# Routed experts' gate weights: turned in float32 and spread through DRAM for all but the first three pairs; expert gates turned one step later

## The edit

The routed pairs after the first three of batch 0 no longer use `pe_select`. Their weights are turned in float32 (`pe_rt`, now also for m = 2 and 3, with m = 2 in PSUM bank 3), written to DRAM rows by `sp_rows` and read back by `sp_spread` into the ring; `weigh` multiplies from SBUF there. Batch 0 of block 2 does both (`dve_split`, then `dve_rt`); batch 1 drops `dve_split`. The gating of batch 1 starts after step 3 and not 4, its later parts come at steps 4 and 5 and not 6 and 7, its turn at 6 and not 8. In block 1 `pe_rt` comes one step later for both batches. In the attentions' last unit but for the drain, ScalarE copies the turned probabilities of unit n-3 before the exponentials of unit n-1.

```diff
--- before.py
+++ after.py
@@ -144,7 +144,7 @@
     RW3 = sb("RW3", [P, 2, TPB, 96], BF16)
     left = sb("left", [P, TPB, NE])
     RT = sb("RT", [NE, B, SEQ])
-    r_rows = nc.dram_tensor("r_rows", (B * NE, SEQ), F32).ap()
+    r_rows = nc.dram_tensor("r_rows", (2 * B * NE, SEQ), F32).ap()
     q1 = sb("q1", [64, SEQ])
     k1 = sb("k1", [64, SEQ])
     v1 = sb("v1", [P, TPB, 64])
@@ -820,9 +820,11 @@
                 if 3 <= i < n + 3:
                     pe_pv(eng, *us[i - 3])
             if kind == "act":
+                if i == n - 1:
+                    act_pt(eng, *us[i - 2])
                 if 0 <= i < n:
                     act_exp(eng, *us[i], half=0)
-                if 2 <= i < n + 2:
+                if 2 <= i < n + 2 and i != n - 1:
                     act_pt(eng, *us[i - 2])
                 if layers == [2] and 2 <= i + 2 < TILES:
                     act_q(eng, 2, i + 2)
@@ -847,8 +849,8 @@
     def nothing(eng, l, t):
         pass
 
-    GATE = {(1, 0): dict(norm=22, logits=24, a=(24, 25, 26), exp=26, b=(27,), turn=28),
-            (1, 1): dict(norm=0, logits=4, a=(4, 5, 6), exp=6, b=(7,), turn=8)}
+    GATE = {(1, 0): dict(norm=22, logits=24, a=(24, 25, 26), exp=26, b=(27,), turn=29),
+            (1, 1): dict(norm=0, logits=4, a=(4, 5, 6), exp=6, b=(7,), turn=9)}
 
     def gate(eng, kind, l, b, i):
 
@@ -1000,25 +1002,36 @@
 
 
 
+    def rt_bank(m):
+        return bank[3 if m == 2 else 6][0:NE, :]
+
     def pe_rt(pe, m):
         pe.wait_ge(S["rw"], m + 1)
-        bank6(pe, "rt_sb", m + 1)
+        if m != 2:
+            bank6(pe, "rt_sb", m + 1)
         for i in range(TPB):
-            mm = pe.transpose(bank[6][0:NE, i * P:(i + 1) * P], RW[m][:, i, :], ident)
+            mm = pe.transpose(rt_bank(m)[:, i * P:(i + 1) * P], RW[m % 2][:, i, :], ident)
         mm.then_inc(S["rt_psum"], 1)
 
     def act_rt(act, m):
         act.wait_ge(S["rt_psum"], m + 1)
-        act.activation(RT[:, m, :], bank[6][0:NE, :], ACT.Copy).then_inc(S["rt_sb"], 1)
+        if m >= 2:
+            act.wait_ge(out_r, 16 * (m - 1))
+        act.activation(RT[:, m % 2, :], rt_bank(m), ACT.Copy).then_inc(S["rt_sb"], 1)
+
+    def dve_rt(dve, m):
+        dve.wait_ge(S["rt_psum"], m + 1)
+        dve.wait_ge(out_r, 16 * (m - 1))
+        dve.tensor_copy(RT[:, m % 2, :], rt_bank(m)).then_inc(S["rt_sb"], 1)
 
     spread = [VOM[0][:, i // 3, 4 + 4 * (i % 3):8 + 4 * (i % 3), :].rearrange("p h c -> p (h c)") for i in range(6)]
 
+    def sp_rows(sp, m):
+        sp.wait_ge(S["rt_sb"], m + 1)
+        sp.dma_start(r_rows[NE * m:NE * (m + 1), :], RT[:, m % 2, :]).then_inc(out_r, 16)
+        sp.wait_ge(out_r, 16 * (m + 1))
+
     def sp_spread(sp, r):
-        if r in (0, NE):
-            b = r // NE
-            sp.wait_ge(S["rt_sb"], b + 1)
-            sp.dma_start(r_rows[NE * b:NE * (b + 1), :], RT[:, b, :]).then_inc(out_r, 16)
-            sp.wait_ge(out_r, 16 * (b + 1))
         if r >= 6:
             sp.wait_ge(S["ys_ready"], r - 5)
         if r < OUT1:
@@ -1028,8 +1041,12 @@
                 at = 2 * (r - OUT1) + h
                 sp.dma_start(spread[r % 6][64 * h:64 * h + 64, :], r_rows[at:at + 1, :].to_broadcast([64, SEQ])).then_inc(in_r[r % 6], 16)
 
+
+    def selected(r):
+        return R2 <= r < R2 + SELECTED
+
     def spread_count(r):
-        return sum(16 if k < OUT1 else 32 for k in range(r % 6, r + 1, 6))
+        return sum(16 if k < OUT1 else 32 for k in range(r % 6, r + 1, 6) if not selected(k))
 
 
     def dve_split(dve, m):
@@ -1128,6 +1145,8 @@
         pe.wait_ge(S["ys_ready"], r - 1)
         pe.matmul(rbank(r)[:, :], sel, T3[:, (t3 - 1) % 2, :], start=True, stop=True).then_inc(S["r_psum"], 1)
 
+    R2 = OUT1 + 16
+    SELECTED = 3
     A1_REST = 3
 
     def first2(eng, kind, o):
@@ -1410,13 +1429,14 @@
             last.then_inc(S["cnorm"], 1)
             dve.wait_ge(S["cnorm"], b + 1)
             dve.tensor_tensor(RW[b][:, :, :], gt[2][:, :, :], gt[3][:, :, :], ALU.subtract).then_inc(S["rw"], 1)
-            dve_split(dve, m)
+            if b == 0:
+                dve_split(dve, m)
+                dve_rt(dve, m)
 
     def act_gate2(act, b):
         act.wait_ge(S["gate"], 26 + 6 * b + 2)
         act.activation(gt[1][:, :, :], gt[0][:, :, :], ACT.Exp).then_inc(S["gate_act"], 1)
 
-    R2 = OUT1 + 16
     NUP = 9
 
 
@@ -1460,20 +1480,20 @@
                 act_y(eng, 2, 5 + n)
         if n == 0 and kind == "dve":
             dve_f_apply(eng, 2, 7)
-        if n == 4:
+        if n == 3:
             if kind == "pe":
                 pe_logits(eng, 2, 1)
             if kind == "dve":
                 dve_gate2a(eng, 1)
             if kind == "act":
                 act_gate2(eng, 1)
-        if n in (6, 7) and kind == "dve":
-            dve_gate2b(eng, 1, n - 6)
-        if n == 8:
+        if n in (4, 5) and kind == "dve":
+            dve_gate2b(eng, 1, n - 4)
+        if n == 6:
             if kind == "pe":
-                pe_rwT(eng, 3)
+                pe_rt(eng, 3)
             if kind == "act":
-                act_rwT(eng, 3)
+                act_rt(eng, 3)
         first3(eng, kind, *divmod(n, NUP))
 
 
@@ -1514,12 +1534,15 @@
 
         up(0)
         up(1)
+        pe_rt(pe, 2)
         pe_rwT(pe, 2)
         for n in range(NF2):
             if n + 2 < NF2:
                 up(n + 2)
             b, k = divmod(n + 1, NUP)
-            if k and n + 1 < NF2:
+            if k and n + 1 < NF2 and selected(r2(n + 1)):
+                if k == 2:
+                    pe.wait_ge(S["rt_sb"], 3)
                 pe_select(pe, r2(n + 1), sel2[:, k - 1, :], 1 + b)
             down(n)
             f2_side(pe, "pe", n)
@@ -1547,12 +1570,16 @@
 
     def dve_f2(dve):
         def weigh(n):
-            dve.wait_ge(S["r_psum"], r2(n) - R2 + 1)
+            r = r2(n)
+            if selected(r):
+                dve.wait_ge(S["r_psum"], r - R2 + 1)
+            else:
+                dve.wait_ge(in_r[r % 6], spread_count(r))
             dve.wait_ge(S["gelu_ready"], n + 1)
             if q2(n) >= 2:
                 q = q2(n) - 2
                 dve.wait_ge(S["o_psum"], 16 + NUP * (q // 8) + q % 8 + 2)
-            dve.tensor_tensor(ys[:, q2(n) % 2, :], up_out[n % 3], rbank(r2(n))[:, :], ALU.mult).then_inc(S["ys_ready"], 1)
+            dve.tensor_tensor(ys[:, q2(n) % 2, :], up_out[n % 3], rbank(r)[:, :] if selected(r) else spread[r % 6], ALU.mult).then_inc(S["ys_ready"], 1)
 
         for n in range(NF2):
             if (n + 1) % NUP:
@@ -2050,8 +2077,13 @@
             sp.wait_ge(S["g_psum"], 16)
             sp.wait_ge(S["vo_psum"], 16)
             load(2)
-            for r in range(OUT1 + 16):
-                sp_spread(sp, r)
+            for r in range(R2 + 16):
+                if r in (0, NE):
+                    sp_rows(sp, r // NE)
+                if r in (R2, R2 + 8):
+                    sp_rows(sp, 2 + (r - R2) // 8)
+                if not selected(r):
+                    sp_spread(sp, r)
             done = 0
             for upto in (TPB, TILES - 1, TILES):
                 sp.wait_ge(S["f3_upd"], upto)
```

## The computation

```python
# block 1: every expert's q, k, v, weighted by the gate rw of the token
rw = _gating(hidden_states, sim_matrix, gates)
q = jnp.einsum('bte,bted->btd', rw, jnp.einsum('btc,ecd->bted', hidden_states, q_proj))
...
mixed = attn[:, :, None, :] * rw[..., None]
return jnp.einsum('bted,edc->btc', mixed, o_proj)

# block 2: shared experts, and routed ones weighted by the gate
probs = jax.nn.softmax(xt @ router_w.T, axis=-1)
topk_p, topk_i = jax.lax.top_k(probs, TOP_K)
gate = jnp.zeros_like(probs).at[jnp.arange(xt.shape[0])[:, None], topk_i].add(topk_p)
up_r = jnp.einsum('th,reh->tre', xt, routed_up)
act = jax.nn.gelu(up_r, approximate=False) * gate[:, :, None]
routed = jnp.einsum('tre,rhe->th', act, routed_down)
```

## Where the time went without the edit

| | |
|---|---|
| time, median of 3 runs | 494.21 us (493.41 to 494.52) |
| the profiled execution's own time | 493.45 us |
| its span | 491.7 us |
| PE busy | 467.9 us (95%) |
| DVE busy | 336.6 us (68%) |
| ACT busy | 261.8 us (53%) |
| POOL busy | 106.1 us (22%) |
| chain that ended last | PE 83%, DVE 8%, ACT 3%, issue 3%, POOL 3% |
| granted TensorE clock | 0.999 of full speed |
| block 2's feed-forward part | 364 to 404 us of the span |

### One profiled run, no edit

How to read it: one execution, slowest core, us unless ns; L and a number is a source line. 1 busy time by engine, 2 the same in 40 slices (tenths; PEclk the granted TensorE clock), 3 DMA queues, 4 the chain that set the end, 5 groups by cost and what they waited for, 6 DMA issues and landing times.

```text
span 491.7 us, 10956 instructions
## 1 busy us (share of the span) xinstructions
PE 467.9 (95%) x3891; PEld 333.7 (68%) x3895; DVE 336.6 (68%) x934; ACT 261.8 (53%) x915; POOL 106.1 (22%) x231
## 2 busy tenths in 40 slices
PE   8999999999999999998999999997999998999976
PEld 4655688888888888886833344785967674666653
DVE  1555878888999888887764443677975556667633
ACT  3444787888877777766700122415865333444431
POOL 1000011111224222320020001034226011244332
PEclk9999999999999999999999999999999999999999
DMA  8910400000000000001354532340000000000000
GB/s 218 320 63 3 171 1 2 1 2 2 2 1 2 1 1 1 3 0 52 108 157 170 162 107 66 98 117 1 1 1 1 1 1 1 4 3 2 3 24 23
DMA packets 12886, 23.35 MB, mean 47 GB/s; under 512 B 2016, under 2 KB 5056, under 8 KB 12448
## 3 DMA queue, kind: packets, MB, share of 16 engines
q1 hardware_dynamic: 12432, 22.33, 14.6%
q10 hardware_dynamic: 400, 0.31, 0.2%
HBM read 22.05 MB, written 0.59 MB: 46 GB/s over the span
## 4 chain that ended last, share of the span: by engine, by line
PE 83%; DVE 8%; ACT 3%; issue 3%; POOL 3%; POOLq 0%; ACTq 0%; DVEq 0%
PE psum L598 14%; PE psum L668 11%; PE psum L648 6%; PE psum L1180 5%; PE psum L1597 3%; PE psum L1183 3%; PE psum L1511 3%; PE psum L669 3%; PE psum L1498 3%; PE psum L286 2%; PE psum L1360 2%; PE psum L309 2%; PE psum L1690 2%; PE psum L1733 2%; PE psum L323 2%
## 5 line engine op out<-in xcount | busy, mean ns | idle before, releaser
L623 ACT ACTIVATE E<-psum,nm 128x154 f32<-128x154 f32 x288 | 110.2, 394 | 49.2 <-DVE nm L613 26.2
L598 PE MATMUL psum<-G,xT 128*128 128x308 f32 x256 | 82.5, 428 | 0.0
L668 PE MATMUL psum<-VOM,PT 128*128 128x128 f32 x576 | 76.4, 275 | 0.5 <-DVE X L687 0.4
L668 PEld LDWEIGHTS psum<-VOM,PT 128*128 128x128 f32 x576 | 70.0, 192 | 1.0 <-DVE X L687 1.0
L623 ACT ACTIVATION_READ_ACCUMULATOR E<-psum,nm 128x1 f32 x288 | 60.1, 209 | 0.0
L635 DVE TENSOR_TENSOR NM<-E,rr 128x512 f32<-128x512 f32 x72 | 50.0, 694 | 2.5
L655 ACT ACTIVATE PT<-psum 128x640 f32<-128x640 f32 x72 | 50.5, 702 | 1.6 <-PE psum L649 1.6
L598 PEld LDWEIGHTS psum<-G,xT 128*128 128x128 f32 x256 | 41.8, 191 | 10.5 <-issue 5.8
L648 PE MATMUL psum<-cf_sb,NM 128*128 128x128 f32 x288 | 43.7, 274 | 3.8 <-ACT PT L655 2.3
L648 PEld LDWEIGHTS psum<-cf_sb,NM 128*128 128x128 f32 x288 | 34.0, 141 | 19.0 <-issue 9.1
L217 POOL TENSOR_SCALAR ve<-mv 128x1 f32<-128x1 f32 x40 | 8.8, 219 | 143.7 <-DVE mv L213 142.9
(11 more groups left out here) (274 smaller groups left out, 903.6 us busy)
## 6 DMA issues: line engine op xcount, KB each, us to landing
VOM<-r_rows SPq DMA_DIRECT2D x32, 256.0 KB, 3.6
VOM<-r_rows SPq DMA_DIRECT2D x32, 128.0 KB, 3.0
w_sb<-in_w SPq DMA_DIRECT2D x1, 2056.0 KB, 7.2
w_sb<-in_w SPq DMA_DIRECT2D x1, 1610.0 KB, 12.3
w_sb<-in_w SPq DMA_DIRECT2D x1, 1024.0 KB, 10.0
w_sb<-in_w SPq DMA_DIRECT2D x5, 192.0 KB, 7.2
w_sb<-in_w SPq DMA_DIRECT2D x3, 256.0 KB, 6.7
X<-in_x SPq DMA_DIRECT2D x1, 512.0 KB, 12.2
```

The costliest lines, as they stand in the source:

```text
L598: mm = pe.matmul(dst, lhs, G[l % 2][:, t // TPB, h:h + 2, :], start=True, stop=(l != 1))
L623: a = act.activation(E[:, u % 2, j, 0:KEYS], sview(u)[j // 2][:, (j % 2) * KEYS:(j % 2 + 1) * KEYS], ACT.Exp, bias=nm[:, u % 2, j:j + 1], ...
L668: pe.matmul(o, PT[:, u % 2, j, :], VOM[l % 2][:, t // TPB, 4 * g + j, :], start=(g == 0 and j == 0), stop=False)
```

## A guess before measuring

TensorE was taken to bound the kernel where the change acts, with slack on VectorE, ScalarE and the queue. Terms summed to 5.2 us, 4.8 kept, giving 489.4 us, range 487.6 to 492.0.

## On the chip

Run time went down by 1.1%.

The changed kernel takes 488.44 us (487.86 to 488.87, 4 runs) against 494.37 us (493.41 to 494.62, 4 runs) of the kernel before on the same chip: 5.9 us less, the ratio is 0.9892 with a 95% interval of 0.9880 to 0.9905. The forecast was 489.4 us, 487.6 to 492.0.

What follows compares the result with a forecast made beforehand.

Steps and rivals of the forecast that it cites:

- The turns: Block 1: the turns waited 1.9 and 0.6 us for VectorE's gate weights; one step later, 2.2 of 2.5 us come back.
- nothing behind needed the rows earlier: Block 1: after the turns move one step later, nothing behind needs their rows for some units.
- The selects: Block 2's routed steps, an unbroken TensorE run: thirteen of sixteen selects go, 13 x 0.22 = 2.9 us.
- wait of the second batch's turn: Block 2, batch 1: the turn stands behind earlier gating without the split, so its wait of 0.7 us goes.
- second turn of batch 0: Block 2, batch 0: a second turn is added, costing about 0.4 us on the path.
- stall at batch 1's first routed step: Block 2, batch 1: the rows arrive just when the first routed step needs its product; a stall of 0.5 us.
- VectorE's copy, stall at step 2: Block 2, batch 0: VectorE gains an extra copy of about 0.7 us before its normalizations; no stall was put for it.
- the way to the slower side: Block 2: late copy pushes VectorE's last normalization into GpSimd's long writes, batch 1's steps each wait; 496 us, slower 0.05.
- the way through DRAM: Block 2, batch 1: turn ends about 381.5 us; copy 0.6, write 1.6, read 3.3 us, in halves, end about 387.4.
- The wait for the split: Block 2, batch 1: the turn's wait of 0.7 us goes, as the earlier gating no longer has the split.
- ScalarE's order: Attention ends: earlier copy of probabilities takes about 0.4 of a 1.0 us wait in block 1, next to nothing in block 2.
- that allowance: Whole kernel: the sum of 5.2 us was cut to 4.8 for neighbours that end the waits anew.

## Review

### Why the prediction was right

**What made the kernel 5.9 us faster.** Two things in about equal parts, and two smaller ones. In block 1 TensorE, which is busy 95% of the span, stood 1.9 us and 0.6 us for gate weights that VectorE had not ready; with the turns (TensorE's transpositions of these weights) one step later it does not. Those two turns alone brought the kernel from 493.64 to 491.20 us, 2.03 us by the trace. In block 2 thirteen select matmuls of 0.22 us each left an unbroken run of TensorE; block 2's part alone (the weights by way of DRAM and the earlier gating, all else as before) brought 491.96 us, 1.84 us by the trace. ScalarE's earlier copy of the probabilities gives about 0.8 us by the trace. The rest is the clock: in about a third of the executions of kernels with the wait of 1.9 us the granted clock falls, in the trace that caught it right after that wait, and in none of the twelve without it.

Alone the three parts give 4.6 us by the traces. By the mean spans of the executions whose clock did not fall they give 2.1, 1.9 and 1.2 us, and the whole change gives 5.0 us (486.5 against 491.5), as its trace does beyond a scatter at the start. The other 0.9 us of the 5.9 are most likely falls: the clocks of the four timings of the kernel before beside the result are not on record, but three of them, 494.21, 494.52 and 494.62 us, lie where in all 30 later executions of this kernel only those with a fall lie (494.21 to 494.91; those without one 492.51 to 493.81).

**The turns.** The forecast was 2.2 us of the 2.5 us of waiting; the trace of the turns alone gives 2.03. Of the first wait 0.33 us came back as a wait for ScalarE's copy of the probabilities. That nothing behind needed the rows earlier held: the stages that read them did not grow. Not foreseen was that the longer wait also brings the clock down in about a third of the executions: with it, 21 of 59 had a mean clock of 0.997 or less, without it none of 12. This adds some 0.5 us to what the wait costs on the mean, and would account for the two turns alone gaining more by time (2.4 us) than by the trace: against the executions of the kernel before at full clock alone they gain 2.2 us.

**The selects.** The forecast was that 13 x 0.22 = 2.9 us come off the path. A routed step took 0.86 + 0.22 + 0.89 = 1.97 us of the chain before and takes 0.86 + 0.89 = 1.75 us after. No run took the selects away alone, but the steps of both traces show it directly, and the earlier gating alone brings only 0.23 us of the stage's gain.

**What was given back in block 2.** The forecast for the stage was 2.6 us (its terms add up to 2.7), and 1.97 us came. Counted from the starts of the same products in both traces, the terms are these; the measured ones add up to 1.9 us:

| term | forecast | measured |
|---|---|---|
| thirteen selects | -2.9 | -2.9 |
| wait of the second batch's turn | -0.7 | -0.65 |
| second turn of batch 0 | +0.4 | +0.14 |
| stall at batch 1's first routed step | +0.5 | +0.48 |
| VectorE's copy, stall at step 2 | none | +1.0 |

The term that failed is the missing one: the prediction named the late copy on VectorE and GpSimd's long writes only as the way to the slower side and put nothing for them into the sum. It also took the meeting of the two for something that the copy would bring about, while VectorE's normalization already lasted 2.33 us beside GpSimd's write in the kernel before; the copy only made both end 1.1 us later in TensorE's work, too late for the product of step 2. With the copy moved to ScalarE the wait is gone and the stage is 1.00 us shorter. The profile lists this wait with 0.75 us of idle time; the product behind it then adds 1.16 us to the chain and not 0.89, and so the stall costs 1.0 us. In the same way the stall at the first routed step of batch 1 shows 0.21 us of idle time but costs 0.48 us: from up product to up product that step takes 2.23 us, and 1.75 us without a stall.

```profile
383.68 1.02 PE L1518 MATMUL psum<-YT,w_sb 128*128 128x512 f32 x2
384.91 1.16 PE L1531 MATMUL psum<-w_sb 128*128 128x128 f32 x8 [0.21 <-DVE w_sb L1582]
385.91 1.02 PE L1518 MATMUL psum<-YT,w_sb 128*128 128x512 f32 x2
```

The 0.5 us forecast for it were right, and the way through DRAM ended where it was put, within half a microsecond. The chain of the changed kernel over it (start us, us, what):

```profile
378.15 0.45 PE psum L1013 x4
378.60 0.02 issue
378.62 0.59 ACT RT L1020
379.22 0.02 issue
379.23 1.56 DMA r_rows<-RT
380.80 0.02 issue
380.81 0.44 SPq L1042
381.26 0.04 issue
381.30 2.84 DMA VOM<-r_rows
384.14 0.02 issue
384.17 0.70 DVE w_sb L1582
384.87 0.04 issue
384.91 1.16 PE psum L1531 x8
```

Copy 0.59, write 1.56, second half's issue 0.44, read 2.84 us: some 6.8 us from the turn's start to the product, beside which TensorE has three steps of work, up and down, to do. The earlier gating is what makes room for it; alone it was worth 0.23 us. The Trainium skill, "DMA: Bandwidth & Descriptors", section "Anatomy of one DMA", puts most of a fixed cost of about 2 us into the confirmation that the last byte has landed, for transfers issued by GpSimd. The rows here were issued by SyncE, and their 32 KB took 1.56 us; no run here splits that time.

**The wait for the split.** Forecast 0.7 us, and it is gone. With the earlier gating alone it only shrank to 0.4 us, so it took the removal of the split as well, as the prediction said.

**ScalarE's order.** Forecast 0.4 us at the end of block 1's attention and next to nothing in block 2. The first came as 0.4 to 0.5 us: the wait of 1.0 us for ScalarE's copy gave way to one of 0.42 us for VectorE. The second came as 0.35 us, which was missed: the prediction had VectorE's norm as what comes next there.

**Why the time lies 1 us below the forecast.** The sum of the terms was 5.2 us, cut to 4.8 us for new waits. The change itself gives 5.0 us: that allowance, the cheap second turn and ScalarE's order in block 2 (0.35 us) made good the stall of 1.0 us that the sum lacked. Of the 1 us below the forecast only 0.2 us are therefore the change's own. The rest is most likely the falls of the clock, which raised the time that the forecast started from and which the prediction did not know of; that the gain was nearer 6 than 5 us is luck.

### What to carry to other kernels

When one engine is busy 95% of the span, look first for the waits that stand in the middle of its work for a small result of another engine: moving the consumer one step later cost one number in a table and gave as much as the whole rebuilding of block 2's routed part. Work taken off the limiting engine by way of DRAM needs its whole way (copy, write, issue, read, here 5.4 us) covered by steps already queued, so the first few consumers of a batch keep the old path, or the producer comes earlier. And a copy put on an engine with slack still delays what that engine does next: here the same copy on ScalarE instead of VectorE made the stage 1.0 us shorter. A wait also costs more than the idle time listed for it where the product behind it takes longer than it would in an unbroken run: 0.75 us listed here were 1.0 us on the path.

### What the runs showed of the hardware

A single idle time of TensorE of 1.91 us, after more than 200 us of nearly unbroken work, was followed in one trace by a fall of the granted clock from 1.0 to 0.50 (2.4 to 1.2 GHz) for about 3 us, into the work that followed; this cost 1.62 us there. It happens in some executions and not in others of the same kernel (11 of 30 of the kernel before). The trace before has the same idle time of 1.91 us and no fall. That the falls seen only as a lower mean clock stand at the same place is shown by their number alone: 21 of 59 executions with this idle time, none of 12 without.

VectorE's tensor-scalar operation of SBUF into SBUF, 0.35 us by itself, lasts 2.2 to 2.5 us while GpSimd's tensor-tensor operation runs (2.33 us in the kernel before, 2.54 in the changed one, 2.19 with the copy on ScalarE) and the next VectorE operation starts as that ends. Its multiplications with one operand in PSUM kept 0.69 us beside the same GpSimd operation (at 368.77 us with the copy on ScalarE), and the first one with both operands in SBUF, beside the end of one GpSimd operation and the start of the next, stretched only from 0.69 to 0.77 us, in the changed kernel to 0.86 us. The Trainium skill, "GPSIMD Engine Reference", section "Key points", says that GpSimd shares its SBUF interfaces with VectorE and contends with operations in a two-port mode or with two SBUF inputs; the tensor-scalar operation has one SBUF input and was held all the same, and that it ran in a two-port mode is not shown by any run here; of contention with two SBUF inputs the trace shows little (0.69 to 0.77 or 0.86 us), though what part of that multiplication ran beside GpSimd's is not separated.

The first float32 products of the program take 0.68 us in one execution and 1.03 us in another (L286, by the chain), while the profile shows the full clock for both. It moves the whole span by up to 0.9 us (6.17 to 7.04 us at the same instruction). What decides it stays open. A hint: in the timelines the pair lasts 1.23 us in the trace before, just what a pair of products of 308 columns (L598) took at the granted clock of 0.50, against 0.68 us at 1.0, so the clock may have been lower there than the profile shows.
